# Low-rank path of a residual kernel: z from two stacked matmuls in place of three

### What does this kernel compute?

```python
def _L0(x, subjects, weights, bias):
    out = jnp.einsum('bct,bcd->bdt', x, weights[subjects])
    return out + bias[subjects][:, :, None]

def _L1(x, W, A, Bm, scalings, adapter_idx):
    H = jnp.einsum('btd,od->bto', x, W)
    xa = jnp.einsum('btd,brd->btr', x, A[adapter_idx])          # rank 16
    delta = jnp.einsum('btr,bor->bto', xa, Bm[adapter_idx])
    return H + delta * scalings[adapter_idx][:, None, None]

x = x + _L0(x, itok_B_0_7, weights, bias)                       # x: (128, 128, 1024), float32
x = x + _L1(x, W, A, Bm, scalings, itok_B_0_6)
```

### Which lines change?

The stack of y gets a fourth block: y's high part stands in the first three, y's low part in the fourth, at columns 96 to 111. z is then two matmuls over this 112-column stack, one with n's high part and one with its low part, accumulated in the same bank. VectorE writes one low copy of y in place of three. The first three blocks of z hold the product of y's high part and the last the product of its low part, so `load_b` fetches B's high part a fourth time for the last block, and the three bias rows stand at rows 112 to 114 in place of 96 to 98. The copy of B in DRAM holds two parts in place of three.

```diff
@@ -37,8 +37,8 @@
     Q = O // 4
     WIDE = HALF + RANK
     QUAD = 32
-    STACK = 2 * QUAD + RANK
-    ROWS = 3 * QUAD + 3
+    STACK = 3 * QUAD + RANK
+    ROWS = STACK + 3
     N = 7
     E_, O_ = 0, 1
 
@@ -55,7 +55,7 @@
 
     OUTS = [(C11, E_, 0, 0), (C12, E_, 1, 1), (C22, O_, 1, 0), (C21, O_, 0, 1)]
 
-    scratch_b = nc.dram_tensor("scratch_b", (3, ADAPTERS, RANK, O), FP32, kind="Internal").ap()
+    scratch_b = nc.dram_tensor("scratch_b", (2, ADAPTERS, RANK, O), FP32, kind="Internal").ap()
     scratch_v = nc.dram_tensor("scratch_v", (ADAPTERS, 3, O), FP32, kind="Internal").ap()
     scratch_bias = nc.dram_tensor("scratch_bias", (SUBJECTS, 3, D), FP32, kind="Internal").ap()
 
@@ -79,7 +79,7 @@
         s5 = sb("s5", [C, HALF], FP32)
         u2 = sb("u2", [C, HALF], FP32)
         y_part = sb("y_part", [C, 2, RANK], FP32)
-        y = sb("y", [C, 2, 2, 3 * QUAD], F32R)
+        y = sb("y", [C, 2, 4 * QUAD], F32R)
         zt = sb("zt", [P, 2, D], F32R)
         ident = sb("ident", [P, P], FP32)
         index = sb("index", [1, 2, BATCH], I32)
@@ -209,7 +209,7 @@
             return BANKS[c][:, :, 0:Q]
 
         def thrice(ap):
-            return ap.rearrange("c (q r) -> c q r", r=QUAD)[:, :, 0:RANK]
+            return ap.rearrange("c (q r) -> c q r", r=QUAD)[:, 0:3, 0:RANK]
 
         def quarters(ap):
             return ap.rearrange("c (h n) -> c h n", h=2)
@@ -239,11 +239,11 @@
             def load_b(j, p):
                 a = adapter_of(2 * j + p)
                 s = subject_of(2 * j + p)
-                for q in range(3):
+                for q, part in enumerate((HI, LO, HI, HI)):
                     sp.dma_start(plain(b_now[QUAD * q:QUAD * q + RANK, p, :]),
-                                 scratch_b[q, bass.ds(a, 1)].rearrange("a r o -> (a r) o")).then_inc(b_loaded[p], 16)
-                sp.dma_start(plain(b_now[3 * QUAD:ROWS, p, :]), scratch_v[bass.ds(a, 1)].rearrange("a r o -> (a r) o")).then_inc(b_loaded[p], 16)
-                sp.dma_start(plain(zt[3 * QUAD:ROWS, p, :]), scratch_bias[bass.ds(s, 1)].rearrange("s r d -> (s r) d")).then_inc(b_loaded[p], 16)
+                                 scratch_b[part, bass.ds(a, 1)].rearrange("a r o -> (a r) o")).then_inc(b_loaded[p], 16)
+                sp.dma_start(plain(b_now[STACK:ROWS, p, :]), scratch_v[bass.ds(a, 1)].rearrange("a r o -> (a r) o")).then_inc(b_loaded[p], 16)
+                sp.dma_start(plain(zt[STACK:ROWS, p, :]), scratch_bias[bass.ds(s, 1)].rearrange("s r d -> (s r) d")).then_inc(b_loaded[p], 16)
 
             def store(j, p):
                 sp.wait_ge(out_ready, 4 * j + 2 * p + 2)
@@ -282,12 +282,12 @@
             sp.wait_ge(a4_lo, 1)
             load_a(1)
             sp.wait_ge(b_lo, 1)
-            for q, part in enumerate((HI, LO, HI)):
-                sp.dma_start(scratch_b[q].rearrange("a r o -> (a r) o"), o_sb[:, part, :]).then_inc(b_kept, 16)
+            for part in (HI, LO):
+                sp.dma_start(scratch_b[part].rearrange("a r o -> (a r) o"), o_sb[:, part, :]).then_inc(b_kept, 16)
             sp.wait_ge(v_lo, 1)
             for r, part in enumerate((HI, LO, HI)):
                 sp.dma_start(scratch_v[:, r, :], plain(b_now[0:ADAPTERS, part, :])).then_inc(v_kept, 16)
-            sp.wait_ge(b_kept, 48)
+            sp.wait_ge(b_kept, 32)
             sp.wait_ge(v_kept, 48)
             sp.wait_ge(bias_kept, 48)
             load_b(0, E_)
@@ -451,11 +451,11 @@
 
             def high_y_odd(j):
                 act.wait_ge(yo_ready, j + 1)
-                copy(thrice(y[:, O_, HI]), y_part[:, 1:2, :].to_broadcast([C, 3, RANK])).then_inc(y_hi, 1)
+                copy(thrice(y[:, O_]), y_part[:, 1:2, :].to_broadcast([C, 3, RANK])).then_inc(y_hi, 1)
 
             def high_y_even(j):
                 act.wait_ge(done, N * j + 4)
-                copy(thrice(y[:, E_, HI]), BANKS[X][:, 0:1, Q:Q + RANK].to_broadcast([C, 3, RANK])).then_inc(y_hi, 1)
+                copy(thrice(y[:, E_]), BANKS[X][:, 0:1, Q:Q + RANK].to_broadcast([C, 3, RANK])).then_inc(y_hi, 1)
 
             def high_z(j, p):
                 act.wait_ge(z_done, 2 * j + p + 1)
@@ -605,15 +605,15 @@
 
             def low_y_even(j):
                 dve.wait_ge(g_hi, 4 * j + 1)
-                minus(thrice(y[:, E_, LO]), BANKS[X][:, 0:1, Q:Q + RANK].to_broadcast([C, 3, RANK]), plain(thrice(y[:, E_, HI]))).then_inc(y_lo, 1)
+                minus(y[:, E_, 3 * QUAD:STACK], BANKS[X][:, 0, Q:Q + RANK], plain(y[:, E_, 0:RANK])).then_inc(y_lo, 1)
 
             def low_y_odd(j):
                 dve.wait_ge(y_hi, 2 * j + 2)
-                minus(thrice(y[:, O_, LO]), y_part[:, 1:2, :].to_broadcast([C, 3, RANK]), plain(thrice(y[:, O_, HI]))).then_inc(y_lo, 1)
+                minus(y[:, O_, 3 * QUAD:STACK], y_part[:, 1, :], plain(y[:, O_, 0:RANK])).then_inc(y_lo, 1)
 
             def low_z(j, p):
                 dve.wait_ge(z_hi, 2 * j + p + 1)
-                minus(zt[2 * QUAD:STACK, p, :], OUT[2 * QUAD:STACK, p, 0:D], plain(zt[2 * QUAD:STACK, p, :])).then_inc(z_lo, 1)
+                minus(zt[2 * QUAD:2 * QUAD + RANK, p, :], OUT[2 * QUAD:2 * QUAD + RANK, p, 0:D], plain(zt[2 * QUAD:2 * QUAD + RANK, p, :])).then_inc(z_lo, 1)
 
             def make_u2(j):
                 dve.wait_ge(done, N * j + 3)
@@ -676,7 +676,7 @@
 
             for part, value in enumerate((1.0, 2.0, -1.0)):
                 nc.vector.memset(plain(ones[:, part, :]), value).then_inc(cleared, 1)
-            nc.vector.memset(plain(y[:, :, :, :]), 0.0).then_inc(cleared, 1)
+            nc.vector.memset(plain(y[:, :, :]), 0.0).then_inc(cleared, 1)
             nc.vector.memset(plain(zt[:, :, :]), 0.0).then_inc(cleared, 1)
             low_x(0, 0)
             low_w(0)
@@ -816,8 +816,8 @@
 
                 pe.wait_ge(y_lo, 2 * j + p + 1)
                 pe.wait_ge(n_lo, 2 * j + p + 1)
-                for n, (a, b) in enumerate(PASSES):
-                    last = nc.tensor.matmul(OUT[0:STACK, p, 0:D], y[:, p, a, 0:STACK], n_now[:, p, b, :], start=(n == 0), stop=(n == 2))
+                for part in (HI, LO):
+                    last = nc.tensor.matmul(OUT[0:STACK, p, 0:D], y[:, p, 0:STACK], n_now[:, p, part, :], start=(part == HI), stop=(part == LO))
                 last.then_inc(z_done, 1)
 
             def output(j, n, parts):
@@ -825,7 +825,7 @@
                 pe.wait_ge(g_lo, 4 * j + which + 1)
                 for m, (gs, ns) in enumerate(PASSES):
                     nc.tensor.matmul(OUT[:, b, :], n_now[:, p, ns, :], g[:, which, gs, :], start=(m == 0), stop=False)
-                pe.wait_ge(b_loaded[p], 16 * 5 * parts)
+                pe.wait_ge(b_loaded[p], 16 * 6 * parts)
                 nc.tensor.matmul(OUT[:, b, :], zt[0:ROWS, p, :], b_now[0:ROWS, p, HALF * h:HALF * (h + 1)], start=False, stop=True).then_inc(out_done, 1)
 
             def outputs_before(j, i, k):
```

### Where does the old version spend its time?

One profiled execution on the slowest core, in us unless ns is written; L12 is line 12 of the kernel. 1 busy time (PEld: TensorE's weight loads), 2 busy tenths in 40 slices (PEclk: granted clock), 3 DMA queues, 4 the chain that ended last, 5 costly groups with the idle time before them and its releaser, 6 DMA issues.

```text
span 1629.2 us, 39863 instructions
## 1 busy us (share of the span) xinstructions
PE 1587.0 (97%) x12214; PEld 1537.4 (94%) x12214; DVE 971.6 (60%) x1637; ACT 746.3 (46%) x1691; POOL 329.6 (20%) x471
## 2 busy tenths in 40 slices
PE   4699999999999999999999999999999999999998
PEld 4599999999999999999999999999999999999998
DVE  7665665665655655655655655655655655655653
ACT  5244444444444444444444444444444444444443
POOL 4221121121121121121121121221221221221220
PEclk9899999999999999999999999999999999999999
DMA  4233333333333333333333333333333333333331
GB/s 162 82 137 110 117 114 107 117 118 106 116 120 106 114 122 106 112 124 105 113 124 104 114 124 102 116 121 104 116 118 106 115 116 110 112 116 113 109 126 72
DMA packets 91783, 185.06 MB, mean 114 GB/s; under 512 B 16586, under 2 KB 49764, under 8 KB 91772
## 3 DMA queue, kind: packets, MB, share of 16 engines
q1 hardware_dynamic: 91772, 184.92, 33.3%
HBM read 116.07 MB, written 68.79 MB: 113 GB/s over the span
## 4 chain that ended last, share of the span: by engine, by line
PE 96%; DVE 2%; DMA 1%; issue 0%; ACT 0%; SPq 0%; POOL 0%; DVEq 0%; POOLq 0%
PE bank L788 79%; PE bank L827 11%; PE bank L829 4%; PE bank L820 2%; DVE w_narrow L589 0%; DVE w_wide L589 0%; DVE raw_w L589 0%; DMA raw_w<-wt_dram 0%; DVE xs L589 0%; DMA scratch_v<-b_now 0%; DVE s_raw L589 0%; DVE s L592 0%; DVE u L693 0%; DVE raw_ab L715 0%; PE bank L881 0%
## 5 line engine op out<-in xcount | busy, mean ns | idle before, releaser
L788 PE MATMUL bank<-w_wide,xs 128*128 128x272 f32 (+1 forms) x6144 | 821.6, 287 | 23.9 <-POOL w_wide L340 15.8
L788 PEld LDWEIGHTS bank<-w_wide,xs 128*128 128x128 f32 x6144 | 785.6, 190 | 35.5 <-issue 15.7
L788 PE MATMUL bank<-w_narrow,xs 128*128 128x256 f32 x4608 | 593.8, 283 | 5.8 <-DVE w_narrow L589 5.8
L788 PEld LDWEIGHTS bank<-w_narrow,xs 128*128 128x128 f32 x4608 | 578.9, 191 | 17.2 <-issue 6.1
L827 PE MATMUL bank<-g,n_now 128*128 128x512 f32 x768 | 220.1, 395 | 0.2 <-DVE zt L589 0.2
L349 POOL TENSOR_TENSOR n_raw<-n_raw,ident 128x128 f32<-128x128 f32 x128 | 103.2, 825 | 441.3 <-DMA n_raw<-w_dram 441.3
L589 DVE TENSOR_TENSOR xs<-s_raw,xs 128x512 fp32r<-128x512 f32 x192 | 140.3, 731 | 79.7 <-ACT xs L405 79.6
L405 ACT ACTIVATE o_sb<-bank 128x512 f32<-128x512 f32 x256 | 152.5, 596 | 59.2 <-PE bank L829 59.2
L589 DVE TENSOR_TENSOR xs<-x_raw,xs 128x512 fp32r<-128x512 f32 x256 | 177.0, 691 | 3.5 <-ACT xs L405 3.5
L592 DVE TENSOR_TENSOR s_raw<-x_raw 128x512 f32<-128x512 f32 x64 | 44.5, 695 | 212.6 <-DMA x_raw<-xt_dram 212.6
L336 POOL TENSOR_TENSOR w_wide<-a_raw,w_wide 128x64 fp32r<-128x64 f32 x64 | 48.5, 758 | 602.4 <-ACT w_wide L405 602.4
(11 more groups left out here) (64 smaller groups left out, 922.8 us busy)
## 6 DMA issues: line engine op xcount, KB each, us to landing
x_raw<-xt_dram SPq DMA_DIRECT2D x128, 512.0 KB, 3.3
out_dram<-o_sb SPq DMA_DIRECT2D x128, 512.0 KB, 2.6
b_now<-scratch_b SPq DMA_DIRECT2D x384, 64.0 KB
a_raw<-at_dram SPq DMA_DIRECT2D x128, 64.0 KB, 2.3
n_raw<-w_dram SPq DMA_DIRECT2D x128, 64.0 KB, 1.9
raw_w<-wt_dram SPq DMA_DIRECT2D x4, 1024.0 KB, 7.3
b_now<-scratch_v SPq DMA_DIRECT2D x128, 12.0 KB
zt<-scratch_bias SPq DMA_DIRECT2D x128, 1.5 KB
```

What stands on the lines that cost most here:

```text
L788: last = nc.tensor.matmul(banks[:, h, 0:width], xs[:, i, a, k, :], moving, start=(FIRST[i] and k == 0 and n == 0), stop=(k == KC - 1 and n ...
```

### What were the times without the change?

| | before |
|---|---|
| median of 3 runs | 1631.86 us (1629.55 to 1632.58) |
| the profiled execution's own time | 1631.17 us |
| its span in the profile | 1629.2 us |
| mean granted TensorE clock | 0.994 of full speed |
| TensorE matmuls (PE) busy | 1587.0 us, 97%, 12214 instructions |
| VectorE (DVE) busy | 971.6 us, 60% |
| ScalarE (ACT) busy | 746.3 us, 46% |
| GpSimd (POOL) busy | 329.6 us, 20% |
| DMA | 185.06 MB, mean 114 GB/s |

### What did the forecast say?

The prediction took TensorE's matmul stream to bound the kernel; 128 removed matmuls at 0.067 us gave 8.6 us, all other terms 0, so 1631.86 - 8.6 = 1623.2 us (as it stated), range 1620.0 to 1627.5 us.

### Did it help?

The edit hardly moved the run time (-0.27%).

The changed kernel takes 1626.46 us (median of 11 runs, 1625.97 to 1627.55) against 1631.35 us of the kernel before on the same chip (11 runs, 1629.55 to 1632.58): 4.9 us less, a ratio of 0.9973 with a 95% interval of 0.9964 to 0.9982. It is faster, by a little more than half of what was forecast. Its 11 runs fall into two groups, six from 1625.97 to 1626.46 us and five from 1627.31 to 1627.55 us; the profiled execution, 1627.41 us, is in the upper one.

What follows compares the result with a forecast made beforehand.

Steps and rivals of the forecast that it cites:

- TensorE bounds the kernel, and VectorE's saving is worth nothing: From 120 to 800 us TensorE's matmuls are busy for all 680 us, VectorE for 405.51 us; fewer low copies gain nothing.
- The removed matmul is worth 0.067 us a batch, 8.6 us: In z, each of the 128 batches loses one of three matmuls, 0.067 us each: 8.6 us less.
- The two other matmuls cost what they did: In z, the two matmuls that stay stream the same 128 columns, so nothing was added for them.
- The way to the other side: z matmuls paced by their stack's load: 0.094 us each, 0.188 us for two, about 1630.3 us; within 0.2% had chance 0.10.
- The argument against that mechanism: Behind each z, a matmul with a full 128-column load follows without a visible step, so loads would not pace z.
- The start of the kernel counted as nothing, give or take 1.5 us: Before the first output, one write of B's copy goes and one fetch is added: 0, give or take 1.5 us.

### Why was the prediction right on the direction and too high on the gain?

Here z is the group of matmuls, one group for each of the 128 batches, that multiplies the stack of y with n; a chunk is a piece of the large product, whose matmuls stream 256 or 272 columns each over a stack of 128.

**The main cause.** Behind its start the kernel is TensorE's stream of matmuls: in the profile after, they are busy for all of the 680 us from 120 to 800 us. Taking one of z's three matmuls out, with the stack left at 80 columns and the product of y's low part left out, made the kernel 9.4 us faster (1621.68 against 1631.09 us). The change takes the same matmul out but widens the stack to 112 columns, and gains 4.9 us (1626.46 against 1631.35 us). So about half of the gain went into the wider stack. A short matmul waits here for the load of its own stationary stack: with 80 columns the next load started 68 to 72 ns later, with 112 columns 96 to 98 ns. Halving z's streamed columns from 128 to 64 over the 112-column stack left the distances behind z's second load and the chunk's first at 96.2 and 111.7 ns, and the time at 1625.25 us, where a z paced by its stream would have saved 7.4 us.

The Trainium skill, on its page "TensorE: Matmul & The Clock Gate", section "LDWEIGHTS (loading the stationary operand)", gives the load's time as the number of stationary columns over 1.2, in ns, whatever the contraction dimension. By that rule 80, 112 and 128 columns take an estimated 67, 93 and 107 ns; the traces agree within some 7%, with 68 to 72, 96 to 98 and 112 ns.

**TensorE bounds the kernel, and VectorE's saving is worth nothing: right.** VectorE's busy time went from 971.6 to 968.1 us and no gap opened or closed on TensorE in the 680 us.

**The removed matmul is worth 0.067 us a batch, 8.6 us: right, if a little low.** With the narrow stack kept, the stretch from z's first matmul to the second matmul of the chunk behind it shrank by 69.6 ns a batch, 8.9 us, and the time by 9.4 us.

**The two other matmuls cost what they did: this is the step that failed.** The prediction added nothing for them, since they stream the same 128 columns. But the wider stack cost 0.028 us a batch: with the change the same stretch shrank by 41.4 ns instead of 69.6, and 128 x 28.2 ns = 3.6 us. Taken off 8.9 us it leaves 5.3 us, near the measured 4.9. By the times the term is larger: the changed kernel is 4.8 us above the one with two matmuls over the narrow stack (1626.46 against 1621.68 us). What is beyond the 3.6 us lies mostly in the chunks and outputs behind z, and no run shows its cause. That the time lies inside the forecast range of 1620.0 to 1627.5 us owes nothing to the sum, which had no term for the load. (The sum itself, 1631.86 - 8.6, is 1623.3 and not 1623.2 us.)

**The way to the other side was the right mechanism at a wrong price.** The prediction named the load of the stack as what could pace z, let both matmuls grow by 112/80, to 0.188 us for a z, came to 1630.3 us, and argued against it. The load of z's first matmul, though, is under way while a chunk's matmul streams its 256 or 272 columns. The next load started 117.9 ns later with 80 columns and 117.6 ns with 112: 32 more columns were free there. Only the second load is exposed, and a z costs 0.062 + 0.096 = 0.158 us between starts. The rule that fits each of these distances is the larger of two times, the stream of the matmul before and the load of the stack. A stream takes 116 to 129 ns for a chunk's matmul and 60 to 62 ns for the 128 columns of a z, by the starts of the matmuls; a load takes the 68 to 112 ns above.

**The argument against that mechanism was a misreading.** The prediction said that a chunk's full 128-column load follows each z without a visible step. The step was in the trace, inside a merged piece of the chain. Two pieces of the chain before (start us, us, what):

```profile
813.37 0.79 PE bank L788 x6
815.09 1.46 PE bank L788 x12
```

In the kernel before and in the one after, the six chunk matmuls behind the second z take 0.79 us, while twelve take 1.46 us, so six should take 0.73: the 0.06 us more are put down to the load of the first chunk matmul's 128 columns, which z's 128-column stream is too short to cover. In the kernel before, the chunk's second matmul starts 177.5 ns behind its first, where chunk matmuls are otherwise some 122 ns apart.

**The start of the kernel counted as nothing, give or take 1.5 us: held.** The fourth fetch, put alone into the kernel before, gave 1631.88 against 1631.09 us, a ratio of 1.0004 (0.9995 to 1.0013), and left the distance from pair to pair at 24.507 us. In the profiled execution after, the second pair's first z came 1.3 us later than before (99.75 against 98.42 us). The mean granted clock was 0.57 of full speed from 81 to 84 us, that is mostly 1.2 GHz, behind TensorE's 5.9 us of idling for the first output's transfer; before, it was 0.95 in that stretch, behind 5.2 us of idling. The fourth fetch isn't needed for this: with two matmuls over the narrow stack, and no fourth fetch, the clock was 0.55 there and the pair came 0.9 us late. The loop's 5.1 us less these 1.3 us are the 3.8 us by which the two profiled spans differ; how the other executions started, no trace shows.

**What stays open.** The number of stack columns is also the number of partitions that the matmul writes, and no run separates the two outright. It speaks for the load that the second z matmul starts 61.7 ns behind the first with 112 columns and 60.0 ns with 80: writing more partitions doesn't by itself hold up the next matmul. Between the times and the sums of the distances from z's first matmul to the chunk's second lie 0.4 us for the change, 0.5 us with two matmuls over the narrow stack and 1.9 us with three over the wide one.

### What carries over to other kernels?

Where TensorE is the bound, try pricing a matmul by the larger of two times, the stream of the one before it and the load of its own stationary operand; this fits the distances of these kernels. Where the stream is the shorter one, as here with some 60 ns for 128 streamed columns against 68 to 112 ns for stacks of 80 to 128, narrow the stack: fewer streamed columns left the pace as it was. Folding an operand into a wider stack to save a pass pays only the difference: here 70 ns saved and 28 ns given back in the stretch around z. Look for the step in the distances between starts of weight loads, since merged pieces and overlapped durations hide it.

### What did the runs show of the hardware that was not expected?

Halving the streamed columns of a short matmul from 128 to 64 changed nothing in the pace around it: 337.1 against 337.4 ns from the first of two such matmuls to the second chunk matmul behind them. The time that the shorter stream freed appeared as a longer wait for the chunk's second matmul (209.6 against 179.8 ns behind its first), so that a group's share of the chain can fall, 0.16 to 0.13 us, with the pace unchanged. The whole kernel took 1625.25 us against 1626.46 us, with ranges that overlap.
